# Expert stages of a transformer-like kernel: float32 up matmuls with weight tiles fetched by DMA, in place of split fp32r matmuls with weights kept on chip

## What was changed

The up projection is done by plain float32 matmuls, one for each 128 hidden features. The splitting of rows and weights goes, and with it `up_hi`, `up_lo`, both loads of all up weights, and VectorE's subtraction in `plan`. For each tile the ScalarE queue now fetches the expert's 128 x 512 weights (256 KB) from DRAM into one of four buffers. Rounds have 12 tiles instead of 8; row, result and y buffers are 6 each instead of 8; `gated` has three buffers instead of two. TensorE does up of tile t+2, turns tile t+4, then does down of tile t. No tile past the last is computed or loaded. The second row buffer of the attention stage (`hffn`) has memory of its own.

```diff
-STEP = 8
+STEP = 12
 XTILES = -(-(TOKENS * TOPK // XROWS + NE - 1) // STEP) * STEP
-LOADED = XTILES + STEP
+SLOTS = 6
+LOADED = XTILES
+ROUNDS = XTILES // STEP
+WSLOTS = 4
+GSLOTS = 3
...
-        xt_parts = pair2("xt_parts", [P, 2, XROWS], F32R)
-        gated = pair2("gated", [P, HCH, XROWS], F32)
+        xt = pair2("xt", [P, XROWS], F32)
+        gated = [sb(f"gated{i}", [P, HCH, XROWS]) for i in range(GSLOTS)]
...
-        up_lo = sb("up_lo", [P, NE * 2 * HID], F32R)
...
-                for t in range(STEP):
+                for t in range(SLOTS):
                     load(t, t)
-                with sp.Fori(0, XTILES // STEP) as n:
+                def reload(n, i):
+                    sp.wait_ge(gated_ready, done(f, n * STEP + i) + GATED_FIRST)
+                    load(n * STEP + (i + SLOTS), i % SLOTS)
+
+                with sp.Fori(0, LAST) as n:
                     for i in range(STEP):
-                        sp.wait_ge(gated_ready, n * STEP + (i + 1 + f * N_GATE))
-                        load(n * STEP + (i + STEP), i)
-                for i in range(STEP):
-                    sp.wait_ge(xtile_in[i], 16 * (LOADED // STEP) * (f + 1))
-                    sp.wait_ge(y_stored[i], 16 * (XPARTS * (XTILES // STEP) * (f + 1) + 1))
+                        reload(n, i)
+                for i in range(STEP - SLOTS):
+                    reload(LAST, i)
...
-            sp.dma_start(up_raw, w_up).then_inc(experts_in, 16)
...
-            pool.wait_ge(experts_in, 16 * len(EXPERTS))
-            nc.gpsimd.tensor_copy(up_hi[:], up_raw).then_inc(hi_ready, 1)
...
-                def split_x(t, i):
-
-                    act.wait_ge(xtile_turned, t + (4 + f * N_TURN))
-                    nc.scalar.activation(xt_parts[(i + 3) % 2][:, 0, :], ps_xt[(i + 3) % 2], ACT.Copy).then_inc(xhi_ready, 1)
-
-                def weights(t, i, e):
-
-                    nc.scalar.activation(tile_up[i % 2][:, 0, :], up_hi[:, bass.ds(e * (2 * HID), 2 * HID)].bitcast(F32), ACT.Copy).then_inc(whi_ready, 1)
+                def empty_x(t, i):
+
+                    act.wait_ge(xtile_turned, done(f, t))
+                    nc.scalar.activation(xt[i % 2][:], ps_xt[i % 2], ACT.Copy).then_inc(xt_ready, 1)
+
...
+                def weights(i, e):
+
+                    nc.scalar.dma_start(tile_up[i % WSLOTS][:], w_up[:, bass.ds(e * (2 * HID), 2 * HID)]).then_inc(tile_up_in[i % WSLOTS], 16)
+
+                def steps(n, left):
+
+                    first = n * STEP
+                    e = read(mybir.EngineType.Activation, tile_expert[0:1, bass.ds(first + 2 + WSLOTS, min(STEP, left - 2 - WSLOTS))], NE - 1)
+                    for i in range(STEP):
+                        if i + 2 < left:
+                            silu_up(first + i + 2, i + 2)
+                        if i + 2 + WSLOTS < left:
+                            weights(i + 2 + WSLOTS, e[i])
+                        if i + 4 < left:
+                            empty_x(first + i + 4, i + 4)
 
                 act.wait_ge(table_ready, f + 1)
...
-                def up(t, i):
-
-                    pe.wait_ge(xlo_ready, t + (2 + f * N_TURN))
-                    pe.wait_ge(whi_ready, t + (2 + f * N_WEIGHTS))
-                    pe.wait_ge(wlo_ready, t + (2 + f * N_WEIGHTS))
-                    at = (i + 1) % 2
+                def up(n, i):
+
+                    t = n * STEP + i
+                    pe.wait_ge(xt_ready, done(f, t))
+                    pe.wait_ge(tile_up_in[i % WSLOTS], loaded(f, n, WSLOTS, i))
+                    if not (isinstance(t, int) and t < 2):
+                        pe.wait_ge(gated_ready, done(f, t - 2) + GATED_FIRST)
                     for h in range(2 * HCH):
-                        cols = slice(h * P, (h + 1) * P)
-                        hi, lo = (tile_up[at][:, part, cols] for part in range(2))
-                        nc.tensor.matmul(ps_up[at][:, h, :], hi, xt_parts[at][:, 0, :], start=True, stop=False)
-                        nc.tensor.matmul(ps_up[at][:, h, :], hi, xt_parts[at][:, 1, :], start=False, stop=False)
-                        last = nc.tensor.matmul(ps_up[at][:, h, :], lo, xt_parts[at][:, 0, :], start=False, stop=True)
+                        last = nc.tensor.matmul(ps_up[i % 2][:, h, :], tile_up[i % WSLOTS][:, h * P:(h + 1) * P], xt[i % 2][:],
+                                                start=True, stop=True)
                     last.then_inc(up_ready, 1)
 
-                def turn_x(t, i):
-                    slot = (i + 3) % STEP
-                    pe.wait_ge(xtile_in[slot], round_of(t + 3, i + 3, f * (LOADED // STEP)))
+                def turn_x(n, i):
+
+                    pe.wait_ge(xtile_in[i % SLOTS], loaded(f, n, SLOTS, i))
                     for part in range(XPARTS):
-                        last = nc.tensor.transpose(ps_xt[(i + 3) % 2][:, part * P:(part + 1) * P], xtile[slot][:, part, 0:D], ident)
+                        last = nc.tensor.transpose(ps_xt[i % 2][:, part * P:(part + 1) * P], xtile[i % SLOTS][:, part, 0:D], ident)
                     last.then_inc(xtile_turned, 1)
 
-                def down(t, i, e):
-
-                    pe.wait_ge(gated_ready, t + (1 + f * N_GATE))
+                def down(n, i, e):
+
+                    t = n * STEP + i
+                    pe.wait_ge(gated_ready, done(f, t) + GATED_FIRST)
+                    pe.wait_ge(ytile_ready, done(f, t - 2) + YTILE_FIRST)
                     for part in range(XPARTS):
                         tokens = slice(part * P, (part + 1) * P)
                         y = ps_y[i % 2][:, part * D:(part + 1) * D]
                         for h in range(HCH):
-                            last = nc.tensor.matmul(y, gated[i % 2][:, h, tokens], wdown_sb[:, bass.ds(e * (HCH * D) + h * D, D)],
+                            last = nc.tensor.matmul(y, gated[i % GSLOTS][:, h, tokens], wdown_sb[:, bass.ds(e * (HCH * D) + h * D, D)],
                                                     start=(h == 0), stop=(h == HCH - 1))
                     last.then_inc(y_ready, 1)
 
+                def steps(n, left):
+
+                    e = read(mybir.EngineType.PE, tile_expert[0:1, bass.ds(n * STEP, STEP)], NE - 1)
+                    for i in range(STEP):
+                        if i + 2 < left:
+                            up(n, i + 2)
+                        if i + 4 < left:
+                            turn_x(n, i + 4)
+                        down(n, i, e[i])
+
                 pe.wait_ge(table_ready, f + 1)
-                for t in range(-3, 0):
-                    if t + 1 >= 0:
-                        up(t, t)
-                    turn_x(t, t)
-                with pe.Fori(0, XTILES // STEP) as n:
-                    first = n * STEP
-                    e = read(mybir.EngineType.PE, tile_expert[0:1, bass.ds(first, STEP)], NE - 1)
-                    for i in range(STEP):
-                        up(first + i, i)
-                        down(first + i, i, e[i])
-                        turn_x(first + i, i)
+                turn_x(0, 0)
+                turn_x(0, 1)
+                for t in range(2):
+                    up(0, t)
+                    turn_x(0, t + 2)
+                with pe.Fori(0, LAST) as n:
+                    steps(n, 2 * STEP)
+                steps(LAST, STEP)
...
-                if f == FIRST:
-                    dve.wait_ge(hi_ready, 1)
-                else:
-                    dve.wait_ge(experts_in, 16 * (len(EXPERTS) + 1))
-                nc.vector.tensor_tensor(up_lo[:], up_raw, up_hi[:].bitcast(F32), ALU.subtract).then_inc(lo_ready, 1)
...
-                def split_x(t, i, e):
-
-                    nc.vector.tensor_copy(tile_bias[(i + 3) % STEP][:], up_bias_sb[:, bass.ds(e * (2 * HCH), 2 * HCH)])
-                    dve.wait_ge(xhi_ready, t + (4 + f * N_TURN))
-                    at = (i + 3) % 2
-                    nc.vector.tensor_tensor(xt_parts[at][:, 1, :], ps_xt[at], xt_parts[at][:, 0, :].bitcast(F32),
-                                            ALU.subtract).then_inc(xlo_ready, 1)
-
-                def weights(t, i, e):
-
-                    nc.vector.tensor_copy(tile_up[i % 2][:, 1, :], up_lo[:, bass.ds(e * (2 * HID), 2 * HID)].bitcast(F32)).then_inc(wlo_ready, 1)
-
-                def add_bias(t, i, e):
-
-                    dve.wait_ge(y_ready, t + (1 + f * N_BACK))
-                    dve.wait_ge(y_stored[i], stored_before(t, i, f))
-                    nc.vector.tensor_tensor(ytile[i][:], ps_y[i % 2].rearrange("p (h d) -> p h d", d=D),
...
 
+                def steps(n, left):
+
+                    e = read(mybir.EngineType.DVE, tile_expert[0:1, bass.ds(n * STEP, min(STEP + 4, left))], NE - 1)
+                    for i in range(STEP):
+                        if i + 2 < left:
+                            gate(n, i + 2)
+                        add_bias(n, i, e[i])
+                        if i + 3 < left:
+                            place_rows(n, i + 3)
```

(150 more changed lines are left out.)

24 lines of the change are left out of this document (5 added, 19 removed).

## The program it belongs to

```python
x = x + attn_a(layernorm(x), ...)
x = x + ffn(layernorm(x), ...)
x = x + attn_b(layernorm(x), ...)
x = x + ffn(layernorm(x), ...)
```

```python
scores = einsum('bsd,nd->bsn', x, Wr) + br
w = softmax(scores); _, idx = top_k(scores + biases_N, 2)
val = w[idx] / sum(w[idx])
h = einsum('md,ndh->nmh', x_MD, Wl1) + bl1          # [8, tokens, 512]
a, b = h[..., :256], h[..., 256:]
y = einsum('nmh,nhd->nmd', silu(a) * b, Wl2) + bl2
out = sum over the two chosen experts of val * y
```

## Where the time went without the edit

| | before |
|---|---|
| median of 3 runs | 1177.27 us (1175.18 to 1178.73) |
| profiled execution: time | 1176.54 us |
| profiled execution: span | 1174.7 us |
| TensorE (PE) busy | 808.8 us, 69% |
| VectorE (DVE) busy | 906.4 us, 77% |
| ScalarE (ACT) busy | 668.2 us, 57% |
| GpSimd (POOL) busy | 631.6 us, 54% |
| DMA, mean over the span | 95 GB/s, 111.79 MB |

### One profiled run, no edit

One profiled execution on the slowest core, in us unless ns is written; L12 is line 12 of the kernel. 1 busy time (PEld: TensorE's weight loads), 2 busy tenths in 40 slices (PEclk: granted clock), 3 DMA queues, 4 the chain that ended last, 5 costly groups with the idle time before them and its releaser, 6 DMA issues.

```text
span 1174.7 us, 21163 instructions
## 1 busy us (share of the span) xinstructions
PE 808.8 (69%) x5110; PEld 662.6 (56%) x5111; DVE 906.4 (77%) x2976; ACT 668.2 (57%) x1788; POOL 631.6 (54%) x597
## 2 busy tenths in 40 slices
PE   3588787766249999991675776757642299999930
PEld 1366666665149999991242334334321299999930
DVE  5689988875738787772699999999986287777757
ACT  2767766751136666663775756566422266666645
POOL 3005554564537777774117556655653477777740
PEclk9888877875569999996778677678765599999975
DMA  8013322211323333333121223121119433333349
GB/s 255 19 55 91 90 85 74 76 60 61 96 75 100 98 98 96 98 89 103 54 72 54 74 90 105 44 75 43 54 37 264 82 93 99 96 99 100 90 130 332
DMA packets 144880, 111.79 MB, mean 95 GB/s; under 512 B 15779, under 2 KB 135724, under 8 KB 144464
## 3 DMA queue, kind: packets, MB, share of 16 engines
q1 hardware_dynamic: 126928, 77.58, 24.2%
q0 software_dynamic: 17920, 33.88, 8.9%
HBM read 62.84 MB, written 50.64 MB: 97 GB/s over the span
## 4 chain that ended last, share of the span: by engine, by line
PE 39%; DVE 32%; issue 10%; ACT 6%; POOL 6%; DMA 5%; DVEq 1%; SPq 0%; POOLq 0%; ACTq 0%
PE banks L965 8%; PE banks L946 6%; PE banks L948 5%; PE banks L947 5%; POOL queue_dram L508 5%; DVE rope_c L1414 4%; DVE stats L1095 3%; PE banks L828 3%; PE banks L842 2%; PE banks L882 2%; PE banks L955 2%; PE banks L854 2%; DMA out<-xmid 2%; DVE den L1320 1%; DVE top L1371 1%
## 5 line engine op out<-in xcount | busy, mean ns | idle before, releaser
L519 POOL DMA_INDIRECT result_dram<-ytile,result_row x288 | 284.1, 986 | 131.6 <-DVE ytile L1259 70.2
L508 POOL DMA_INDIRECT queue_dram<-hffn,place_i x192 | 226.1, 1178 | 186.8 <-DVE place_i L1177 114.0
L946 PE MATMUL banks<-xt_parts,tile_up 128*128 128x256 f32 x584 | 176.9, 303 | 13.4 <-DVE tile_up L1253 13.4
L1239 DVE SCALAR_TENSOR_TENSOR gated<-banks,tile_bias,gated 128x256 f32<-128x256 f32 x292 | 127.9, 480 | 64.6 <-ACT gated L690 63.3
L947 PE MATMUL banks<-xt_parts,tile_up 128*128 128x256 f32 x584 | 164.7, 282 | 0.0
L948 PE MATMUL banks<-xt_parts,tile_up 128*128 128x256 f32 x584 | 164.6, 282 | 0.0
L690 ACT ACTIVATE gated<-banks,tile_bias 128x256 f32<-128x256 f32 x292 | 122.1, 469 | 66.3 <-PE banks L948 63.0
L965 PE MATMUL banks<-wdown_sb,gated 128*128 x1152 | 152.5, 275 | 0.0
L965 PEld LDWEIGHTS banks<-wdown_sb,gated 128*128 128x128 f32 x1152 | 140.4, 191 | 0.2
L508 POOL DMA_INDIRECT queue_dram<-xtiles,place_i x64 | 66.7, 1042 | 112.4 <-DVE place_i L1177 82.8
L946 PEld LDWEIGHTS banks<-xt_parts,tile_up 128*128 128x128 f32 x584 | 111.7, 191 | 19.9 <-issue 16.9
(11 more groups left out here) (210 smaller groups left out, 1990.4 us busy)
## 6 DMA issues: line engine op xcount, KB each, us to landing
xtiles<-queue_dram SPq DMA_DIRECT2D x160, 130.0 KB, 2.2
qkv<-result_dram SPq DMA_DIRECT2D x24, 512.0 KB, 4.1
x_dram<-xres SPq DMA_DIRECT2D x32, 256.0 KB, 2.5
result_dram<-ytile,result_row POOLq DMA_INDIRECT x288
xin<-x SPq DMA_DIRECT2D x16, 256.0 KB, 5.0
xold<-x SPq DMA_DIRECT2D x16, 256.0 KB, 4.7
expo<-w_up SPq DMA_DIRECT2D x2, 2048.0 KB, 9.2
xin<-x_dram SPq DMA_DIRECT2D x16, 256.0 KB, 2.9
```

The costliest lines, as they stand in the source:

```text
L508: nc.gpsimd.indirect_dma_start(queue_dram, bass.IndirectOffsetOnAxis(ap=place_i[s][:, at:at + 1], axis=0), hffn[s][c][:, j, :], None).then ...
L519: nc.gpsimd.indirect_dma_start(result_dram, bass.IndirectOffsetOnAxis(ap=result_row[i][:, h:h + 1], axis=0), ytile[i][:, h, :], None, boun ...
L946: nc.tensor.matmul(ps_up[at][:, h, :], hi, xt_parts[at][:, 0, :], start=True, stop=False)
L1239: last = nc.vector.scalar_tensor_tensor(gated[at][:, h, :], ps_up[at][:, HCH + h, :], tile_bias[(i + 1) % STEP][:, HCH + h:HCH + h + 1], g ...
```

## Timing with the edit

The kernel now needs 1.7% more time.

| | before | after |
|---|---|---|
| median | 1178.86 us (1175.18 to 1181.05, 10 runs) | 1199.12 us (1193.45 to 1201.87, 9 runs) |
| ratio | | 1.0166, 95% interval 1.0146 to 1.0186 |
| profiled execution: time, span | 1176.54 us, 1174.7 us | 1197.45 us, 1195.2 us |
| PE, DVE, ACT, POOL busy | 808.8, 906.4, 668.2, 631.6 us | 850.3, 799.5, 574.0, 615.6 us |
| DMA, mean | 95 GB/s | 120 GB/s |

The change makes the kernel 20.3 us slower. VectorE is 107 us less busy and ScalarE 94 us less; TensorE is 42 us more busy.

The account below looks back on a forecast made before the run. The prediction took TensorE to bound the two expert stages: 1177 us, plus 52 for float32 up matmuls, minus 12 for round starts, 8 for the subtraction and 8 for ways in and out, gives 1201 us, between 1186 and 1220.

Parts of the forecast that it names:

- TensorE bounds the expert stages: Two expert stages of 72 tiles each: TensorE sets the pace at 2.49 us a tile; VectorE's and ScalarE's savings give no time.
- Up costs 52 us more: Up projection: four float32 matmuls take 1.74 us against 1.38, so a tile takes 2.85 us; 52 us more for 144 tiles.
- Round starts give 12 us: Expert stages: six rounds instead of nine, with a deeper lead, save 3 to 8 boundaries of 1.2 us a stage, 12 us.
- The subtraction holds a scatter, 8 us: Each stage: without the subtraction making `up_lo`, a scatter that took 5.20 us instead of 0.96 is freed; 8 us saved.
- A shorter way in and out, 8 us: Each stage's ends: no fp32r tile past the last, second tile not held by VectorE; about 4 us a stage, 8 us.
- Fetching 256 KB a tile hides: Expert stages: fetching 256 KB of weights a tile in 2.85 us should hide behind a lead of four tiles.
- the strongest way to a faster kernel: Up projection: 256-column float32 matmuls cost little more than 128-column ones, scatters (2.56 us a tile) pace; about 1150 us; faster 0.07.

## Afterwards

### Why the prediction was right in its sum and wrong in three of its terms

The forecast was 1201 us, made up of 1177 + 52 - 12 - 8 - 8; measured were 1199.12 us. Direction and main cause held. The main cause of the measured slowdown is TensorE's work for the up projection: four float32 matmuls take 1.73 us a tile where twelve fp32r ones took 1.38 to 1.42, so a tile takes 2.84 us instead of 2.53, 44.5 us over 144 tiles. Put into the kernel before alone, the float32 matmuls made it 35 us slower (1214.53 against 1179.17 us). Taken out of the changed kernel, with all its fetches kept, they made it 38 us faster (1160.79 against 1199.12 us), faster than the kernel before.

Point by point:

- **"TensorE bounds the expert stages."** Held. In twelve tiles of the changed kernel TensorE was busy for 34.09 of 34.09 us. The work taken from VectorE and ScalarE (107 and 94 us busy) gave nothing by itself in the steady step: the changed kernel with twelve fp32r matmuls a tile needs 2.55 us a tile, the kernel before 2.53.
- **"Up costs 52 us more."** The mechanism held and the size was 7.5 us too high: 44.5 us. The new matmuls were sized well, 1.74 us forecast against 1.73. The step that failed is the time of a tile before: 2.49 us was read off one tile of the chain. Steps there alternate between 2.49 and 2.53 us with a longer one ahead of a round's start and behind it; all steps outside a round's start have a mean of 2.53. The Trainium skill, "FP8 and Floating Point Precision", section TensorE Precision Notes, has a true float32 matmul as four passes through the array. The trace is near to that if an fp32r matmul takes one pass, which no run shows: an fp32r matmul of 256 columns follows the last one after 0.12 us, a float32 one takes 1.73 / 4 = 0.43 us, 3.6 times as long.
- **"Round starts give 12 us."** Mis-sized low: 16.5 us. The prediction counted three to eight starts a stage; all eight waits, of 1.08 us in the first stage and 0.97 in the second, went. In the kernel before, TensorE waits there for copies by VectorE and ScalarE that come late because both have just read the round's expert numbers. With VectorE's reading alone taken out of the kernel before, it took 1177.47 us against 1179.17 and still had the waits; with ScalarE's taken out too, they were gone and it took 1166.69 against 1179.86. ScalarE's alone was not taken out. In the changed kernel the engines still read, and no reading reaches TensorE. The longer tile is not what does it: with float32 matmuls in the kernel before, a wait of 0.68 us was left, and in the changed kernel with fp32r matmuls and 2.55 us a tile there was none. Whether the lead (up runs two tiles ahead of down) or the lighter engines would do alone was not tried.
- **"The subtraction holds a scatter, 8 us."** Held. With the 128 x 4096 pass moved to ScalarE the kernel before ran 9 us faster (1170.14 against 1179.17 us), and the longest scatter took 1.01 us ahead of the first stage and 1.25 ahead of the second. The Trainium skill, "GPSIMD Engine Reference", section Key points, says that GpSimd shares its SBUF interfaces with VectorE and contends with VectorE instructions that have two SBUF inputs. The trace agrees: this one has two, ran from 316.87 for 4.42 us, and the scatter that began at 316.92 took 5.20 us. The run changed the engine and the number of inputs at once, so which of them counts isn't shown by it. In the changed kernel 7.7 us came of it; two other scatters were held there, for 1.05 us together.
- **"A shorter way in and out, 8 us."** This step failed: it was worth 1.3 us. On the way in, rows and weights no longer have to be split before the first up, but TensorE works in program order, and both kernels turn two tiles before it. The first up of the kernel before waited for VectorE's copy, 5.34 us after the last scatter had landed. That of the changed kernel waits for the second tile's rows, whose load is issued 2.0 us after that landing (the first tile's was issued after 0.9), and starts after 4.94 us: 0.4 us gained. It runs while the granted clock is 0.52 of full speed (the 1.2 GHz level, after TensorE stood idle for 28.7 us), and there the float32 up takes 3.43 us, against 2.94 for the first fp32r up of the kernel before, at a granted clock of 0.50. On the way out, the up of a tile past the last had covered the silu and the multiplication of the halves (`gate`) for the last tile; without it TensorE waits for them. From the end of the last needed up to the last `ytile` 4.1 us pass instead of 4.6, but then GpSimd has five scatters left to start instead of four, and 7.5 us instead of 6.4 pass from there to the first load of results. The way out became 0.6 us longer a stage.
- **"Fetching 256 KB a tile hides."** Held. No up matmul in the stage's middle waited for a weight tile at 185 GB/s, and with the up work cut, 205 GB/s went through.

The two errors on the main terms (7.5 us too much cost, 4.5 us too little gain) would have made the forecast 12 us too high; the 7 us that the ways in and out did not give pull it back, and so do 1.5 us outside the expert stages. That the sum came within 2 us of the measurement is luck: it is better than its parts.

The prediction named as the strongest way to a faster kernel that a float32 matmul of 256 columns would cost not much more than one of 128, so that GpSimd's scatters set the pace at about 1150 us. It did not come about because the one of 256 takes 0.43 us and the one of 128 takes 0.22. The floor itself is real: with only four fp32r matmuls a tile the changed kernel took 1156.37 us, and GpSimd started a scatter every 1.29 us without a rest.

### What to carry to other kernels

Price a change of matmul type by what the matmuls cost in a row of them on the engine that sets the pace, and take the old time as a mean over a whole round: removing 200 us of busy time from two other engines did not pay for 0.31 us a tile on TensorE. When a wait comes back once per loop round, look at every engine's round start; if two are late at the same point, curing one may show nothing. Know the next floor before you price a gain: without the round waits the kernel before gained 13 us and not 16.5, since GpSimd's scatters were slower than TensorE's tile by then. Work past the end of a loop may cover a wait, so its removal is not pure gain.

### What the runs showed of the hardware

At the start of a round, where they read eight to eleven expert numbers into registers, VectorE stood idle for 1.2 us and ScalarE for 2.0 us.

Where it had work waiting, GpSimd started a scatter of 128 rows every 1.28 to 1.29 us, in the kernel before and in the changed kernel with fp32r matmuls alike, and a load from 98 to 205 GB/s on the DMA engines did not change that in the middle of a stage.

A scatter that began while VectorE ran a `tensor_tensor` that reads two SBUF tiles and had more than 0.13 us left took longer than the usual 0.96 us, and ended 0.83 us after that instruction did. In the kernel before, the subtraction ended at 321.29 and the scatter at 322.12. In the changed kernel, instructions that ended at 314.04 and 316.02 held scatters until 314.86 and 316.85, which accounts for their 1.29 and 1.68 us. In its second stage a scatter that began at 917.90, 0.15 us before such an instruction of 1.23 us, took 0.95 us. Only the subtraction was also tested by taking it away. ScalarE's pass over 128 x 4096, 3.60 us long, ran beside four scatters without holding any.
